# Scores for the maxima of the last two parts from full-height operands, and a new order of calls, in a gated cross-attention and expert layer

### Which function is being tuned?

```python
# 16 heads of 16, 512 queries and 64 keys a batch
q, k, v = heads(LN(x) @ Wq.T + bq), heads(c @ Wk.T + bk), heads(c @ Wv.T + bv)
s = q @ k.T / 4 + (1 - mask) * -10000
x = x + tanh(g_xattn) * merge(softmax(s) @ v)
h = LN(x)
e = argmax(h @ gate_W.T + gate_b)                 # one of 8 experts
inter = relu(h @ wi_W.T + wi_b + (h @ lora_A[e].T) @ lora_B[e].T)
x = x + tanh(g_ffn) * (inter @ wo_W.T + wo_b)     # inter: 1024 wide
```

### What was edited?

For parts 2 and 3 `whole_scores_for_max` takes the place of `scores_for_max`. The new tile `qa` holds, for each half `a`, four heads' queries in one half of the partitions and the mask rows in the other, and `ka` the keys and the repeated identity to match, so one matmul over 128 partitions gives a product with its mask. ScalarE writes the mask rows and the upper halves, GpSimd the lower ones. The maxima wait for half a bank's index in the new order. Parts 0 and 1 compute as before. Besides, the calls of every engine and five of the loads are put in another order, also for parts 0 and 1.

```diff
+        ka = sb("ka", [P, 2, KT, HT // 2, SK], F32R)
+        qa = sb("qa", [P, 2, 2, KT, T], F32R)
...
             load_mask(0)
-            load_wi(1)
-            load_wi(0)
             load_mask(1)
             load_x(2)
+            load_x(3)
+            load_wi(0)
+            load_output_weights()
+            load_wi(1)
             load_lowrank()
-            load_x(3)
-            load_output_weights()
...
+            def late_keys_lower():
+                pool.wait_ge(both_done, 1)
+                pool.tensor_copy(ka[0:SK, 1, :, :, :].rearrange("p g h k -> p (g h) k"),
+                                 both[0:SK, 0, :].unsqueeze(1).to_broadcast([SK, HT, SK])).then_inc(ka_lower, 1)
+                pool.wait_ge(km_done, 2)
+                pool.tensor_copy(ka[0:SK, 0, :, :, :], km[0:SK, 1, :, :, :]).then_inc(ka_lower, 1)
+
+            def late_queries_lower(n):
+                qh_done.wait(pool, n)
+                pool.tensor_copy(qa[0:SK, 0, n % 2, :, :], qh[0:SK, n % 2, :, :]).then_inc(qa_lower.sem, 1)
...
             rstd_x(1)
+            bias_low(0, early_cols)
             keys_low(0)
             keys_low(1)
+            queries_weight_low()
             keys_high(1)
-            bias_low(0, early_cols)
-            queries_weight_low()
+            bias_low(1, later_cols)
+            late_keys_lower()
+            rstd_x(2)
+            rstd_x(3)
             wi_low(0, 0, 1)
-            rstd_x(2)
-            wi_low(1, 0)
+            wi_low(1, 0, 1)
+            scale_x1(0)
+            late_queries_lower(2)
...
+            def late_masks(n):
+                act.wait_ge(m_in[1], DMA)
+                act.wait_ge(const_done, 8)
+                for a in range(2):
+                    r = slice((1 - a) * SK, (2 - a) * SK)
+                    act.activation(qa[r, a, n % 2, :, :], bt[r, cols(n)].unsqueeze(1).to_broadcast([SK, KT, T]), ACT.Identity,
+                                   bias=masked[r, :], scale=MASKED).then_inc(qa_masks.sem, 1)
...
+            def late_queries_upper(n):
+                qh_done.wait(act, n)
+                act.activation(qa[SK:P, 1, n % 2, :, :], qh[SK:P, n % 2, :, :], ACT.Copy).then_inc(qa_upper.sem, 1)
...
             queries_weight_high()
+            late_masks(2)
             split_queries(1, 0, 1)
             wi_high(0)
-            bias_high(1, later_cols)
             maxima_rows(0)
+            late_masks(3)
             probabilities(0, 0)
...
+            def whole_scores_for_max(u, *tiles):
+                for t in tiles:
+                    pe.wait_ge(ka_lower, 2)
+                    pe.wait_ge(ka_upper, 2)
+                    qa_masks.wait(pe, u)
+                    qa_lower.wait(pe, u)
+                    qa_upper.wait(pe, u)
+                    if t == 0:
+                        set_free(pe, ATT_AFTER[u], 2)
+                        set_free(pe, ATT_AFTER[u], 3)
+                    else:
+                        ql_done.wait(pe, u)
+                    for g in range(KT):
+                        for a in range(2):
+                            pe.matmul(smax_ps(u, NT * t + a)[:, g * T:(g + 1) * T], qa[:, a, u % 2, g, t * P:(t + 1) * P],
+                                      ka[:, a, g, :, :].rearrange("p h k -> p (h k)"), start=True, stop=True).then_inc(smax_full.sem, 1)
...
-            scores_for_max(0, 0)
+            scores_for_max(0, 0, 1)
             queries_whole(1)
-            scores_for_max(0, 1)
+            score_bias(0, 1, 2)
+            turn_max(0, 0, 1)
             scores_for_max(1, 0, 1)
-            turn_max(0, 0, 1)
-            score_bias(0, 2, 1, 3, 0)
+            score_bias(0, 3, 0)
+            scores(0, 1)
             scores(0, 0)
-            scores(0, 1)
             less_maxima(0)
             turn_max(1, 0, 1)
...
+            normalize_x(1)
+            split_queries(0, 0, 1)
+            bias_whole(0, early_cols)
             right_x(1)
-            bias_whole(0, early_cols)
-            maxima(0, 0)
-            split_queries(0, 0, 1)
-            maxima(0, 1)
+            maxima(0, 0, 1, 2, 3)
             split_queries(1, 0, 1)
-            maxima(0, 2, 3)
+            bias_whole(1, later_cols)
             maxima(1, 0, 1, 2, 3)
             statistics_x(2)
             normalize_x(2)
```

More of the change, by code:

```diff
@@ L99, in build @@
         gA = sb("gA", [P, KT, 2, GW], F32R)
[L100 removed]
+        bT, bh = sb("bT", [P, U * T], F32R), sb("bh", [P, PARTS * T], F32R)
         kh, kl = sb("kh", [P, KT, NB, SK], F32R), sb("kl", [P, KT, NB, SK], F32R)
         km, kml = sb("km", [P, NB, KT, HT // 2, SK], F32R), sb("kml", [P, NB, KT, 2, SK], F32R)
+        ka = sb("ka", [P, 2, KT, HT // 2, SK], F32R)
+        qa = sb("qa", [P, 2, 2, KT, T], F32R)
         vv = sb("vv", [P, NB, NP, PR])
@@ L109, in build @@
         ones32, mean_of = sb("ones32", [P, PR]), sb("mean_of", [P, P])
-        warm = sb("warm", [P, 512], F32R)
+        warm = sb("warm", [P, T], F32R)
         spare, half, rank, hm = sb("spare", [P, 16]), sb("half", [P, NT]), sb("rank", [P, E]), sb("hm", [P, HT])
@@ L147, in build @@
         tanh_done, bv_done, wob_done = (sem(n) for n in ("tanh_done", "bv_done", "wob_done"))
+        ka_lower, ka_upper = sem("ka_lower"), sem("ka_upper")
+        qa_masks = Events(sem("qa_masks"), 2, PARTS)
+        qa_lower, qa_upper = Events(sem("qa_lower"), 1, PARTS), Events(sem("qa_upper"), 1, PARTS)
         g_full, gc_done, gA_hi, gA_done, gb_done = (sem(n) for n in ("g_full", "gc_done", "gA_hi", "gA_done", "gb_done"))
@@ L158, in build @@
         q_full, qh_done, ql_done = Events(sem("q_full"), KT), Events(sem("qh_done"), KT), Events(sem("ql_done"), KT)
-        smax_full, smax_done = Events(sem("smax_full"), 2 * NT), Events(sem("smax_done"), 2 * NT)
+        smax_full, smax_done = Events(sem("smax_full"), 4 * NT), Events(sem("smax_done"), 2 * NT)
         mT_full, mT_done = Events(sem("mT_full"), NT), Events(sem("mT_done"))
@@ L359, in bias_low @@
                 pool.wait_ge(bt_done, i + 1)
-                pool.wait_ge(bh_done, i + 1)
-                pool.tensor_tensor(bT[0:SK, part], bm[0:SK, part], bh[0:SK, part].bitcast(F32), ALU.subtract).then_inc(bT_lo, 1)
+                if i == 0:
+                    pool.wait_ge(bh_done, 1)
+                    pool.tensor_tensor(bT[0:SK, part], bm[0:SK, part], bh[0:SK, :].bitcast(F32), ALU.subtract).then_inc(bT_lo, 1)
+                else:
+                    for u in range(PARTS, U):
+                        qa_masks.wait(pool, u)
+                    pool.tensor_tensor(bT[0:SK, part].rearrange("p (u t) -> p u t", u=PARTS), bm[0:SK, part].rearrange("p (u t) -> p u t", u=PARTS),
+                                       qa[0:SK, 1, :, 0, :].bitcast(F32), ALU.subtract).then_inc(bT_lo, 1)
+            def late_keys_lower():
[7 more added lines that the diff above has]
+                pool.tensor_copy(qa[0:SK, 0, n % 2, :, :], qh[0:SK, n % 2, :, :]).then_inc(qa_lower.sem, 1)
             def queries_weight_low():
@@ L426, in _ @@
             head_rows(1)
+            head_rows(2)
             clear()
-            head_rows(2)
             head_rows(3)
@@ L433, in _ @@
             rstd_x(1)
+            bias_low(0, early_cols)
             keys_low(0)
             keys_low(1)
+            queries_weight_low()
             keys_high(1)
-            bias_low(0, early_cols)
-            queries_weight_low()
+            bias_low(1, later_cols)
+            late_keys_lower()
+            rstd_x(2)
+            rstd_x(3)
             wi_low(0, 0, 1)
-            rstd_x(2)
-            wi_low(1, 0)
+            wi_low(1, 0, 1)
+            scale_x1(0)
+            late_queries_lower(2)
+            output_bias(0, 0)
+            mean_columns(0)
             wo_low(0)
-            wi_low(1, 1)
-            scale_x1(0)
             scale_x1(1)
-            mean_columns(0)
-            rstd_x(3)
             output_scale(0)
[L449 to L452, removed]
+            wo_low(2)
+            output_bias(0, 1)
+            wo_low(4, 6)
             mean_columns(1)
             output_bias(1, 0)
+            late_queries_lower(3)
+            output_bias(1, 1)
+            output_scale(1)
             scale_x1(2)
+            scale_x1(3)
             mean_columns(2)
-            output_bias(1, 1)
-            output_bias(2, 0)
-            scale_x1(3)
+            output_bias(2, 0, 1)
+            output_bias(3, 0)
+            mean_columns(3)
             output_scale(2)
-            output_bias(2, 1)
-            output_bias(3, 0, 1)
-            mean_columns(3)
             output_scale(3)
+            output_bias(3, 1)
         @block.scalar
@@ L485, in bias_high, with bias_both, late_keys_upper @@
                 act.activation(bT[SK:P, part], bt[SK:P, part], ACT.Identity, bias=masked[SK:P, :], scale=MASKED).then_inc(bT_hi, 1)
-            def bias_both(i, part):
-                act.wait_ge(m_in[i], DMA)
+            def bias_both(part):
+                act.wait_ge(m_in[0], DMA)
```

(226 more changed lines are left out.)

7 lines of the change are left out of this document (1 added, 6 removed).

### Where does the old version spend its time?

How to read it: one execution, slowest core, us unless ns; L and a number is a source line. 1 busy time by engine, 2 the same in 40 slices (tenths; PEclk the granted TensorE clock), 3 DMA queues, 4 the chain that set the end, 5 groups by cost and what they waited for, 6 DMA issues and landing times.

```text
span 106.5 us, 2457 instructions; the slowest of 8 cores (103.2 to 106.5 us)
## 1 busy us (share of the span) xinstructions
PE 99.4 (93%) x941; PEld 88.4 (83%) x941; DVE 66.1 (62%) x188; ACT 43.1 (40%) x79; POOL 38.7 (36%) x83
## 2 busy tenths in 40 slices
PE   4969999999778999999999999999999999999990
PEld 3648877666548999898899999897999999999990
DVE  4533679996499998993278896323884591242511
ACT  4022357738984754414550424470405223222200
POOL 6833549932079288994000430110009400000000
DMA  2899999900000000000010000000101000000022
GB/s 58 191 263 289 272 299 243 344 34 3 0 6 0 3 3 6 0 0 0 6 49 0 26 29 0 0 0 0 55 0 52 0 0 6 0 0 0 6 98 98
DMA packets 3020, 6.50 MB, mean 61 GB/s; under 512 B 336, under 2 KB 1360, under 8 KB 2880
## 3 DMA queue, kind: packets, MB, share of 16 engines
q1 hardware_dynamic: 3008, 6.34, 20.7%
HBM read 5.29 MB, written 1.05 MB: 60 GB/s over the span
## 4 chain that ended last, share of the span: by engine, by line
PE 81%; DVE 9%; DMA 5%; issue 1%; ACT 0%; SPq 0%; DVEq 0%
PE ps L835 8%; PE ps L811 8%; PE ps L837 7%; PE ps L836 7%; PE ps L813 7%; PE ps L812 7%; DMA kb_raw<-kbundle 5%; PE ps L820 4%; PE ps L718 4%; PE ps L728 3%; PE ps L754 3%; PE ps L642 2%; DVE nm L1081 2%; PE ps L665 2%; PE ps L620 2%; PE ps L610 2%
## 5 line engine op out<-in xcount | busy, mean ns | idle before, releaser
L811 PE MATMUL ps<-x1h,wi 128*128 128x256 f32 x64 | 18.6, 291 | 0.0
L835 PE MATMUL ps<-wo,hh 128*128 128x256 f32 x64 | 18.6, 290 | 0.0
L837 PE MATMUL ps<-wo,hl 128*128 128x256 f32 x64 | 18.0, 281 | 0.0
L836 PE MATMUL ps<-wo,hh 128*128 128x256 f32 x64 | 18.0, 281 | 0.0
L813 PE MATMUL ps<-x1h,wi 128*128 128x256 f32 x64 | 17.9, 280 | 0.0
L812 PE MATMUL ps<-x1l,wi 128*128 128x256 f32 x64 | 17.9, 279 | 0.0
L1151 DVE SCALAR_TENSOR_TENSOR hl<-ps,hh 128x512 fp32r<-128x512 f32 x16 | 10.6, 686 | 10.8 <-ACT hh L550 10.8
L550 ACT ACTIVATE hh<-ps 128x512 fp32r<-128x512 f32 x16 | 9.4, 598 | 17.3 <-PE ps L820 13.7
L835 PEld LDWEIGHTS ps<-wo,hh 128*128 128x128 f32 x64 | 12.1, 188 | 1.1 <-issue 0.8
L836 PEld LDWEIGHTS ps<-wo,hh 128*128 128x128 f32 x64 | 12.1, 189 | 0.1
L811 PEld LDWEIGHTS ps<-x1h,wi 128*128 128x128 f32 x64 | 12.0, 188 | 0.1
(11 more groups left out here) (138 smaller groups left out, 218.2 us busy)
## 6 DMA issues: line engine op xcount, KB each, us to landing
ob_raw<-obundle SPq DMA_DIRECT2D x1, 1152.0 KB, 15.6
xt<-x SPq DMA_DIRECT2D x4, 256.0 KB, 9.8
wi_raw<-wiT SPq DMA_DIRECT2D x2, 512.0 KB, 11.1
y<-x SPq DMA_DIRECT2D x8, 128.0 KB, 1.7
bt<-maskT SPq DMA_DIRECT2D x2, 256.0 KB, 10.1
lb_raw<-lowT SPq DMA_DIRECT2D x1, 448.0 KB, 13.8
kb_raw<-kbundle SPq DMA_DIRECT2D x1, 431.0 KB, 5.4
vb_raw<-vbundle SPq DMA_DIRECT2D x1, 320.0 KB, 6.5
```

Of the source, the lines that this page charges most:

```text
L811: pe.matmul(out, wi[:, 0, k, c], x1h[:, f % 2, k, :], start=k == 0 and i % 2 == 0, stop=False)
L835: pe.matmul(o, hh[:, i, c], wo[:, i, 0, :], start=i == 0, stop=False)
L836: pe.matmul(o, hh[:, i, c], wo[:, i, 1, :], start=False, stop=False)
L837: pe.matmul(o, hl[:, i, c], wo[:, i, 0, :], start=False, stop=i == FT - 1).then_inc(o_tile[t].sem, 1)
```

### What were the times without the change?

| what | us |
|---|---|
| time, median of 2 runs (107.23 to 108.33) | 107.78 |
| the profiled execution, its own time | 108.24 |
| its span on the slowest core, core 1 | 106.5 |
| spans of the 8 cores | 103.2 to 106.5 |
| TensorE busy over the span | 99.4 |
| TensorE busy from 34 to 94 us | 60.0 |
| TensorE busy from 28 to 34 us | 4.69 |
| VectorE, ScalarE, GpSimd busy over the span | 66.1, 43.1, 38.7 |

### What was predicted before the run?

TensorE was taken to bound the kernel from 34 to 94 us, with a chain mostly through TensorE and VectorE before. Terms -0.6 + 0.4 + 0.3 sum to about zero, with a few tenths possibly returned: 107.5 us, between 105.8 and 109.2.

### Faster or slower?

The edit saved 0.58% of the run time.

The changed kernel took 106.95 us (median of 41 runs, 105.64 to 107.56) against 107.52 us before (40 runs, 106.33 to 108.81). The ratio, which leaves out the slow runs of either kernel (over 1.5% above its fastest), is 0.9942, with a 95% interval of 0.992 to 0.9964: about 0.6 us faster, clear of noise and well inside 2%.

What follows compares the result with a forecast made beforehand.

Steps and rivals of the forecast that it cites:

- -0.6 us from the matmul form: TensorE, parts 2 and 3: eight full-height matmuls replace twelve half-height ones for the maxima's scores, saving 0.30 us a part.
- +0.7 us in the early stretch: Before TensorE's full stretch: about 0.4 us from VectorE's second mask operation and about 0.3 us through GpSimd's queue.
- a few tenths back from the order: New order of the tail and of 26 to 33 us, where TensorE idles a little, may return a few tenths.
- Copies would fit in the room of ScalarE and GpSimd after 34 us: Copies filling the new operands have room there; hidden matmuls stand between query split and scores; no added time claimed.
- +0.4 us for VectorE's second mask operation ahead of part 1's maxima: Between query split and part 1's maxima: a 0.44 us operation moves the back-to-back reductions' end by about 0.4 us.
- part 1's maxima come last: Early stretch: part 0's maxima end earlier, but nothing later on the chain begins sooner, as part 1's hold it.
- +0.3 us through GpSimd's queue: Added GpSimd work delays x(2)'s reciprocal root some 2 us; VectorE's 1.41 us gap hides most, about 0.3 us passes.
- the strongest way to a slower kernel: GpSimd waits for ScalarE's late mask rows; TensorE's full stretch starts 1.5 us later, for 109.2 us; no separate chance.

### Why was the prediction right?

The prediction was 107.5 us, within 2% the likeliest, as -0.6 us from the matmul form, +0.7 us in the early stretch and a few tenths back from the order. The kernel took 106.95 us, 0.6 us less than before. The largest term held and bounded the change; the terms against it mostly did not show in the time. That the total came within 0.6 us is partly luck: two steps of the early stretch were wrong, and were too small to matter.

- **The main cause: TensorE no longer changes between full and half height for the maxima of parts 2 and 3.** The prediction priced it at 0.30 us a part from one stretch of the trace. From part 2's first query matmul to the last matmul the kernel went from 69.95 to 69.25 us, 0.35 us a part. With half-height matmuls put back in the changed order, in four separate visits instead of two (a visit is a series of half-height matmuls between full-height ones), that stretch took 70.58 us, 0.33 us more for each visit. By the timeline one visit costs 0.38 to 0.39 us over full-height ones at their full pace, whether it holds one tile's scores or two. The Trainium skill says of this, in "TensorEngine Tiling (Array Packing)", Key Properties, that changing the tiling mode, and not just the tile, drains TensorE. The traces agree, with 0.23 us steps inside the visit and 0.2 us extra at each of its two ends.
- **The size of that term.** The prediction counted twelve matmuls of 1.16 us against eight of 0.96 and the slow matmul behind. It left out the matmuls ahead of the visit, which are slowed as well: a pair of transposes advances by 0.22 instead of 0.12 us. With them the two visits of the kernel before cost some 0.8 us (0.39 and 0.42). It also took all full-height matmuls at 0.12 us; two of the four groups of full-height scores in the changed kernel lose 0.05 and 0.17 us. The two omissions go against each other and leave about 0.6 us; the last 0.1 us of the 0.70 measured was not traced, and the order of calls is a candidate for it.
- **It did not say why.** It read the twelve matmuls as dearer than the eight. In the middle of a visit they are not: 0.47 us a tile in both forms. With this reason one also sees what would not help: fewer half-height matmuls in a visit.
- **Copies would fit in the room of ScalarE and GpSimd after 34 us: true only with the new order.** With the full-height form alone in the old order of calls, and GpSimd's copies placed ahead of its other work, the kernel took 1.0024 times the time before (0.9986 to 1.0062), no gain: TensorE lost 0.53 us before part 3's scores and 0.25 us before a score bias of part 2. Without these two the stretch from part 2's first query matmul would be 69.27 us, so the form itself saves 0.7 us in either order. With the copies placed later, TensorE was idle for 1.8 us and the kernel was about 2% slower than before. In the changed kernel TensorE has other matmuls to run meanwhile.
- **+0.4 us for VectorE's second mask operation ahead of part 1's maxima: real, but not over the time before.** The maxima ended at 22.89 us against 22.80, keys landed 0.16 us later, as VectorE had started its run of work earlier, with the query splits of part 0. In the kernel before, TensorE reached the turning of part 1's maxima at 22.91 us, 0.11 us after they were complete: its own work for part 0 held it. So the claim that part 1's maxima come last was wrong for the kernel before. It is right for the changed one: there TensorE comes first, and the turning takes 0.22 to 0.28 us longer on six cores. On the other two the mask operation ran beside a GpSimd multiplication and took 0.93 and 1.03 us, and TensorE waited 0.41 and 0.52 us for the maxima.
- **+0.3 us through GpSimd's queue: failed.** The reciprocal root of x(2) came 0.74 us later, not 2 us. The two key copies took 0.60 and 0.61 us, not the 1.3 estimated from a subtraction of the same width, and 2.51 us of weight splitting had moved from ahead of it to behind. GpSimd did wait for ScalarE's mask rows, which the prediction named as the strongest way to a slower kernel, but for 1.07 us only. VectorE's gap before the weight sums shrank from 1.41 to 0.23 us and let nothing through.
- **The early stretch as a whole.** With the new TensorE and VectorE order for parts 0 and 1 alone the kernel was slower, 1.0056 (1.0021 to 1.0091), so that order by itself is no source of the gain. In the full change, from part 0's first score matmul to part 2's first query matmul, six cores took 17.71 to 17.83 us and two 18.45 and 18.54, against 18.10 to 18.43 before. What this adds to the time stays open: the late stretch alone gives 0.70 us, the timing 0.6 us with an interval of 0.4 to 0.9, so it is within about 0.3 us of nothing.

### What carries over to other kernels?

Where TensorE is full, count the changes between full-height and partial-height matmuls as well as the matmuls: here each round trip cost 0.38 to 0.42 us, over three full-height matmuls' worth. Either gather partial-height work into one visit or fill the missing rows, here with mask rows that saved a separate product. Filling rows needs copies between producer and matmul, so move other work into that gap in the same change: in the old order of calls the new form changed nothing that the timing could show.

### What did the runs show of the hardware?

GpSimd's copy of 64x512 elements took 0.60 us, but 1.90 to 1.91 us on all eight cores when it began 0.1 us behind a VectorE operation with two tensors from SBUF. The two timelines, with full-height scores in the old order of calls and GpSimd's copies ahead of its other work, core 2:

```profile
37.13 1.28 DVE L1085 SCALAR_TENSOR_TENSOR loraB<-lbh,lows,lb_raw 102x1024 fp32r<-102x1024 f32 x1
```

```profile
37.23 1.90 POOL L383 CAST qa<-qh 64x512 fp32r<-64x512 f32 x1
```

It lost 1.30 us, about the length of that operation (1.28 us). The Trainium skill says, in "GPSIMD Engine Reference", Key points, that GpSimd shares its SBUF interfaces with VectorE and contends with operations that have two SBUF inputs; the trace agrees.

It went the other way too. In the four profiled executions with the new early order, VectorE's second mask operation (64x512 elements) took 0.41 to 0.56 us on the 13 cores on which it began ahead of GpSimd's multiplication of the keys (two tensors from SBUF), and 0.93 to 1.31 us on all 18 on which it began up to 0.4 us behind it.

In both profiles the slowest core is one whose first matmuls run at about half pace. In the kernel before, TensorE, core 1 and then core 7:

```profile
6.72 1.08 PE L628 MATMUL ps<-kb_raw,mean_of 128*128 128x40 f32 x4 [1.00 <-DMA kb_raw<-kbundle]
```

```profile
6.42 0.64 PE L628 MATMUL ps<-kb_raw,mean_of 128*128 128x40 f32 x4 [1.22 <-DMA kb_raw<-kbundle]
```

The eight key matmuls behind them took 2.05 us on core 1 and 1.14 on core 7, though the granted clock stands at 1.00, the 2.4 GHz level, on both, and core 7 had idled longer. On core 1 the slow pace ends between 13 and 14 us. From the landed keys to part 2's first query matmul the three cores at half pace took 26.02 to 26.92 us and the other five 24.70 to 25.09, so it makes most of the 2 us spread. What decides it was not found.
